# Two of four duos: transposes of H and tanh(H) summed in PSUM, silu written as the left operand, statistics from a second transpose

**Trace summary.** The page is one execution under the profiler, slowest core; times in us unless marked ns, Lnnn a source line. Parts: engine busy times, 40 slices in busy tenths (PEclk is TensorE's granted clock), DMA queues, the critical chain, the costliest instruction groups (busy, mean ns, idle before and its releaser), DMA issues.

```text
span 175.6 us, 3800 instructions; the slowest of 8 cores (171.8 to 175.6 us)
## 1 busy us (share of the span) xinstructions
PE 164.3 (94%) x1084; PEld 133.9 (76%) x1084; DVE 158.1 (90%) x665; ACT 140.4 (80%) x441; POOL 36.0 (21%) x103
## 2 busy tenths in 40 slices
PE   7687889999999999999999999999999999999970
PEld 7464878878777787888877778888888777787860
DVE  1974999999999999999999999999999999999990
ACT  3593338888899888888889988888888999888860
POOL 4106531211122222222112222222211122222220
PEclk9999999999999999999999999999999999999996
DMA  4710000000000000000000000000000000000003
GB/s 122 204 37 10 6 0 2 0 6 0 2 0 4 0 0 4 0 4 0 0 0 6 0 2 0 4 2 0 0 0 4 2 2 0 4 0 0 2 3 120
DMA packets 1893, 2.41 MB, mean 14 GB/s; under 512 B 208, under 2 KB 1104, under 8 KB 1872
## 3 DMA queue, kind: packets, MB, share of 16 engines
q1 hardware_dynamic: 1872, 2.16, 4.2%
HBM read 1.64 MB, written 0.52 MB: 12 GB/s over the span
## 4 chain that ended last, share of the span: by engine, by line
PE 80%; DVE 6%; DMA 5%; SPq 2%; ACT 2%; issue 1%; POOL 0%; DVEq 0%
PE ps L668 31%; PE ps L657 18%; PE ps L653 15%; PE ps L662 15%; DMA fb_row<-in_L_ffn_b 5%; DVE st L400 2%; ACT T L365 1%; SPq L246 1%; PE ps L609 1%; DVE factors_terms L427 1%; SPq L257 1%; DVE H L509 1%; DVE o_sb L561 1%; DVE root L434 1%; DVE x L499 0%
## 5 line engine op out<-in xcount | busy, mean ns | idle before, releaser
L668 PE MATMUL ps<-w_eff,g_t 128*128 128x128 f32 x480 | 61.2, 281 | 0.0
L668 PEld LDWEIGHTS ps<-w_eff,g_t 128*128 128x128 f32 x480 | 55.8, 192 | 1.9
L314 POOL TENSOR_TENSOR H<-V,b_row 128x128 f32<-128x128 f32 x58 | 26.1, 455 | 116.3 <-ACT V L382 116.3
L561 DVE SCALAR_TENSOR_TENSOR H<-ps,root,b_row 128x128 f32<-128x128 f32 x174 | 49.6, 341 | 0.0
L400 DVE BATCH_NORM_STATS2 st<-G 128x6 f32<-128x256 f32 x120 | 45.1, 424 | 4.4 <-ACT G L370 2.3
L365 ACT ACTIVATE T<-H 128x256 f32<-128x256 f32 x120 | 43.2, 407 | 4.8 <-DVE H L509 3.9
L657 PE MATMUL ps<-T,ident 128*128 128x256 f32 x120 | 41.8, 430 | 0.1
L653 PE MATMUL ps<-H,ident 128*128 128x256 f32 x120 | 38.6, 403 | 0.5 <-DVE H L509 0.5
L374 ACT COPY g_t<-ps 128x256 f32<-128x256 f32 x120 | 35.9, 396 | 0.0
L382 ACT ACTIVATE V<-ps,root 128x128 f32<-128x128 f32 x60 | 22.0, 367 | 15.0 <-PE ps L668 12.6
L662 PE MATMUL ps<-ident,G 128*128 128x128 f32 x240 | 32.3, 278 | 0.0
(11 more groups left out here) (49 smaller groups left out, 66.7 us busy)
## 6 DMA issues: line engine op xcount, KB each, us to landing
adj_in<-in_adj SPq DMA_DIRECT2D x2, 256.0 KB, 4.4
out<-o_sb SPq DMA_DIRECT2D x2, 256.0 KB, 3.5
x_in<-in_x SPq DMA_DIRECT2D x2, 128.0 KB, 3.0
x_in<-in_x SPq DMA_DIRECT2D x1, 256.0 KB, 5.1
gw_sb<-in_L_gnn_weight SPq DMA_DIRECT2D x1, 256.0 KB, 5.8
fw_sb<-in_L_ffn_W SPq DMA_DIRECT2D x1, 64.0 KB, 4.8
gb_row<-in_L_gnn_bias SPq DMA_DIRECT2D x1, 64.0 KB, 7.1
lnw_row<-in_L_ffn_ln_w SPq DMA_DIRECT2D x1, 64.0 KB, 8.2
```

The source lines that it names most:

```text
L314: nc.gpsimd.tensor_tensor((o_sb if final else H)[:, j, e], V[:, j, e], x1b[:, j, e] if final else b_row[:], ALU.add).then_inc(biased[g], 1)
L561: done = stt(out=(o_sb if final else H)[:, j, e], in0=result_ps(g), scalar=root_of(g), in1=x1b[:, j, e] if final else b_row[:], op0=ALU.mu ...
L668: last = nc.tensor.matmul(result_ps(j * DUO + e), g_t[:, j, e], w_eff[:], start=True, stop=True)
```

**Old kernel.**

| what | value |
|---|---|
| time, median of 3 executions | 177.14 us (176.79 to 177.47) |
| the profiled execution, span of its slowest core | 175.6 us |
| spans of the 8 cores | 171.8 to 175.6 us |
| TensorE busy | 164.3 us, 94% |
| VectorE busy | 158.1 us, 90% |
| ScalarE busy | 140.4 us, 80% |
| one of 30 steps (in the chain, 92.63 to 97.47 us) | 4.84 us |
| granted TensorE clock, slowest core | 0.992 |

**Task.**

```python
x = x + gnn(layernorm(x), adj)          # x, adj: (64, 128, 128)
# gnn: y[b,n] = sum over r in 1..4 of (adj == r) @ x @ weight[r], + bias
def step(h, _):
    h = h + 0.01 * tanh(h)
    h = h * sigmoid(h)                   # silu
    h = layernorm(h, ln_w, ln_b)
    h = einsum('bsc,dc->bsd', h, W) + b
    return h, None
x = x + scan(step, layernorm(x), length=30)
```

**Change tried.** For duos 0 and 2, TensorE no longer multiplies by the identity: it transposes H and then T of each graph and adds the two in the PSUM bank. ScalarE takes silu of that transposed sum and writes it straight to g_t, so these duos have no copy. TensorE transposes g_t back into the same bank, and VectorE takes the statistics of these duos from PSUM once that transpose is done. Duos 1 and 3 take the way that duos 1 and 2 took before. Of the graphs that ScalarE scales and GpSimd adds the bias to, 5 becomes 7, and the order of VectorE's results goes from 1, 0, 2, 4, 7, 6 to 1, 0, 2, 5, 4, 6.

```diff
-BY_ACT = (3, 5)
-
-SUM_BY_DVE = (1, 2)
-SUM_BY_PE = (0, 3)
+BY_ACT = (3, 7)
+
+SUM_BY_DVE = (1, 3)
+TURNED_FIRST = (0, 2)
...
             def silu(i, j):
+
                 act.wait_ge(sum_ready[j], i + 1)
-                source = u_ps[j] if j in SUM_BY_PE else U[:, j]
-                nc.scalar.activation(G[:, j], source, ACT.Silu, scale=1.0 / HSCALE).then_inc(silu_ready[j], 1)
+                turned_first = j in TURNED_FIRST
+                nc.scalar.activation(g_t[:, j] if turned_first else G[:, j], u_ps[j] if turned_first else U[:, j],
+                                     ACT.Silu, scale=1.0 / HSCALE).then_inc(silu_ready[j], 1)
...
-                for stage in (tanh, silu, copy_gt):
-                    for j in range(DUOS):
-                        stage(i, j)
+                for j in range(DUOS):
+                    tanh(i, j)
+                for j in range(DUOS):
+                    silu(i, j)
+                for j in SUM_BY_DVE:
+                    copy_gt(i, j)
...
-            def statistics(j, src):
-
-                nc.vector.bn_stats(st[:, j], src[:, j].rearrange("p g c -> p c g")).then_inc(
+            def statistics(j, values):
+
+                nc.vector.bn_stats(st[:, j], values.rearrange("p g c -> p c g")).then_inc(
                     stats_ready[j // PER_WAVE], 1)
...
             def g_stats(i, j):
-                dve.wait_ge(silu_ready[j], i + 1)
-                statistics(j, G)
+
+                if j in TURNED_FIRST:
+                    dve.wait_ge(turned[j], i + 1)
+                    statistics(j, gt_ps[j])
+                else:
+                    dve.wait_ge(silu_ready[j], i + 1)
+                    statistics(j, G[:, j])
...
                 root_step(n, 1, 3)
-                for g in (0, 2, 4, 7, 6):
+                for g in (0, 2, 5, 4, 6):
                     result(i, g)
...
-            def h_plus_tanh(i, j):
+            def turned_sum(i, j):
 
                 pe.wait_ge(h_ready[j], i + 1)
-                if i > 0:
-                    pe.wait_ge(gt_ready[j], i)
-                nc.tensor.matmul(u_ps[j], ident[:], H[:, j], start=True, stop=False)
+                for e in range(DUO):
+                    nc.tensor.matmul(u_ps[j][:, e], H[:, j, e], ident[:], is_transpose=True, start=(e == 0),
+                                     stop=False, skip_group_check=True)
                 if i == 0 and j == 0:
                     warm_up(WARM_BEFORE_STEPS)
                 pe.wait_ge(tanh_ready[j], i + 1)
-                nc.tensor.matmul(u_ps[j], ident[:], T[:, j], start=False, stop=True).then_inc(sum_ready[j], 1)
+                for e in range(DUO):
+                    last = nc.tensor.matmul(u_ps[j][:, e], T[:, j, e], ident[:], is_transpose=True, start=False,
+                                            stop=(e == DUO - 1), skip_group_check=True)
+                last.then_inc(sum_ready[j], 1)
 
             def turn(i, j):
+
                 pe.wait_ge(silu_ready[j], i + 1)
+                source = g_t if j in TURNED_FIRST else G
                 for e in range(DUO):
-                    last = nc.tensor.transpose(gt_ps[j][:, e], G[:, j, e], ident[:])
+                    last = nc.tensor.transpose(gt_ps[j][:, e], source[:, j, e], ident[:])
                 last.then_inc(turned[j], 1)
 
             def linear(i, j):
-                pe.wait_ge(gt_ready[j], i + 1)
+
+                if j in TURNED_FIRST:
+                    pe.wait_ge(silu_ready[j], i + 1)
+                else:
+                    pe.wait_ge(gt_ready[j], i + 1)
                 for e in range(DUO):
                     last = nc.tensor.matmul(result_ps(j * DUO + e), g_t[:, j, e], w_eff[:], start=True, stop=True)
                 last.then_inc(mm_ready[j], 1)
 
             for i in range(STEPS):
-                for j in SUM_BY_PE:
-                    h_plus_tanh(i, j)
-                for stage in (turn, linear):
-                    for j in range(DUOS):
-                        stage(i, j)
+                for j in TURNED_FIRST:
+                    turned_sum(i, j)
+                for j in range(DUOS):
+                    turn(i, j)
+                for j in range(DUOS):
+                    linear(i, j)
```

More of the change, by code:

```diff
@@ L446, in x_stats @@
                 dve.wait_ge(x_loaded[min(j, 2)], 16)
-                statistics(j, x_in)
+                statistics(j, x_in[:, j])
             def shift(w):
@@ L502, in x1_stats @@
                 dve.wait_ge(x1_ready[j], 1)
-                statistics(j, x1)
+                statistics(j, x1[:, j])
             def first_h(j):
```

**Outcome.** New time over old: 1.0687, so slower.

| | before | after |
|---|---|---|
| time, median | 177.24 us (4 runs) | 189.06 us (4 runs) |
| ratio, 95% interval | | 1.0687 (1.0614 to 1.0761) |
| span of the slowest core, profiled execution | 175.6 us | 186.7 us |
| one step | 4.84 us | 5.28 us |
| TensorE, VectorE, ScalarE busy, of 132 us inside the steps | 131.85, 127.59, 117.85 | 116.89, 118.48, 97.44 |

What follows compares the result with a forecast made beforehand. The prediction took TensorE and VectorE, both nearly full, as limits inside the steps. The added hop lengthens a step by about 0.42 us, 12.6 us over 30 steps: 177.1 + 12.6 = 189.7 us, predicted as 189.5 (182 to 195.5).

Steps and rivals of the forecast that it cites:

- the hop: Between ScalarE's silu and VectorE's first statistics: the wait until TensorE has transposed g_t back, 0.45 to 0.5 us a step.
- TensorE is relieved by 1.1 us a step: In TensorE's queue: eight transposes at 0.91 us replace identity products at 2.04 us, so 1.1 us less a step.
- The bound: On the gain inside a step: at most VectorE's 3% idle time, about 0.15 us, because VectorE keeps all its operations.
- The sum: TensorE's saving a step: 2.04 us of identity products against eight transposes at 0.114 us each, 0.91 us.
- the fixed part: Fixed part of the tanh product on TensorE, 0.70 us in the timeline against 0.55 in the chain: about 0.2 us.
- A step grows by 0.42 us: Whole step of the loop: from 4.84 to 5.26 us, which over 30 steps makes 12.6 us.
- Statistics from PSUM may add a little: VectorE's statistics of the changed duos, read from PSUM: may add a little time, no size given.
- The second sum: VectorE's sum, now of duo 3: waits for the last tanh but ends before g_t's transpose back; no size given.
- The way to the faster side: Rival: TensorE's full queue holds the loop through late products; relieved, a step takes 4.7 us, 173 us total; faster 0.13.

**Why the prediction was right, and what it missed.**

The prediction was 189.5 us (182 to 195.5); the time is 189.06 us, 6.9% above before. The main cause is one hop through TensorE. The statistics of duo 0, the first of VectorE's four, used to start 0.03 us after silu. They now wait for a pair of transposes, and start 0.53 us after it. That gap lies in a loop that closes once a step: statistics, roots, scaled result, four tanh, silu. With the old assignment of duos and graphs, the change ran in 189.90 us with the hop and in 175.56 us when the statistics of the two changed duos did not wait for the transpose: 14.3 us, or 0.48 us for each of 30 steps. Without the wait they are taken over g_t, which is not yet transposed back, so over the other axis: the same operations, but not the reference's result. That operand is not what saved the time, as the changed kernel with the wait kept and only the operand changed took 189.62 us.

- *TensorE is relieved by 1.1 us a step, which gives back at most VectorE's idle 0.15 us.* The bound held, the 1.1 us did not show. TensorE's busy time for a step fell by only 0.15 us, from 4.83 to 4.68. The sum priced each transpose at its 0.114 us in a full queue; in the changed kernel they come in pairs that wait for ScalarE or VectorE, and a pair alone takes 0.44 us. The queue is no longer full all the same (116.89 us busy of 132, against 131.85) in a kernel that is slower, so it was not the only limit. With the hop taken away and the old assignment the kernel took 0.9877 (0.9809 to 0.9944) of the time before, and a step in the middle 4.82 us against 4.84.
- *The hop costs 0.45 to 0.5 us.* Right, at the upper end: the gap grew by 0.50 us. The pair of transposes took 0.44 us, and 0.06 and 0.03 us went to the starts behind ScalarE and TensorE. The prediction rounded a difference of 0.70 and 0.55 us up to 0.2 us for the fixed part; as two transposes in a full queue take 0.23 us, the pair's 0.44 us leaves 0.21. The Trainium skill (TensorE: Matmul & The Clock Gate, Part 4: PE-mode transpose) gives about 275 ns for one 128 x 128 transpose of bf16 in a kernel's context. Here one of float32 took 300 ns in the median, and the pair 0.44 us.
- *A step grows by 0.42 us.* In the middle of the scan it grew by 0.44: 0.50 in the gap, less 0.04 from tanh to silu and 0.02 elsewhere. The prediction names no term that takes its 0.45 to 0.5 us for the hop down to 0.42, so that the total came within 0.5 us has some luck in it. From the first tanh to the last, 29 steps on, the time went from 146.2 to 158.0 us, a mean of 0.41 us, because two steps of the kernel before were longer (5.01 and 5.12 us) and the first step grew by less.
- *Statistics from PSUM may add a little.* They added nothing. One takes 424 ns from PSUM and 422 from SBUF, and the changed kernel with its statistics read from SBUF behind the same wait took 189.62 us. The Trainium skill (VectorE: DVE Perf Modes, The TRN2 errata) lists a fixed part of 120 cycles for PSUM against 58 for SBUF, by its 0.96 GHz an estimate of 65 ns more from PSUM. This trace doesn't show it for these statistics, and the measurement decides.
- *The second sum, now duo 3's, ends ahead of the transpose.* Right: it ends at 95.34 us, the transposes at 95.65.
- *The way to the faster side, that TensorE's queue really holds the loop.* What there was of it is the 1.2% by which the kernel without the hop was faster (0.6 to 1.9%, 2.4 us), and no run separates it from ScalarE's two copies less. The hop's 14.3 us outweighed it some six times over.

What the prediction didn't see is a second loop that comes with the reassignment (VectorE sums duo 3 in place of 2, ScalarE and GpSimd take graph 7 in place of 5). ScalarE's scaling of graph 7 waits for TensorE's very last product, and all tanh come behind it. Its price showed as soon as the hop was gone or half hidden: the changed kernel without the hop took 183.08 us, not the 179 expected (175.56 us with the old assignment), and with the statistics of duo 1 put ahead of those of duo 0 it took 182.95 us, both at 5.07 to 5.09 us a step. On the kernel before, the reassignment alone gave 193.70 us where 178 to 181 was expected, and in its chain the products by the identity stand in that loop as well (5.42 us a step). In the changed kernel it costs nothing (189.90 us with the old assignment against 189.06), as the hop's 5.28 us a step is the longer of the two. So the forecast stood, but a forecast of the repaired kernel, made from the same reading, would have been 4 us too low.

**What to carry to other kernels.**

Where two engines are both full in a loop, relieving one gives back only the idle time of the other; read the loop engine by engine and price every new wait in it by the gap between two rows, not by busy time. When a result gets its consumer through one more engine, put operations that don't need it first in the consumer's list: here a change of order alone gave back 6.1 of 11.8 us. And ask of each operation that is moved to another tile which place in the other engine's queue it now waits for: by the chain, graph 7 for graph 5 moved a wait by one duo of products, and on the old kernel the reassignment that holds it cost 9% with no work added.

**What the runs showed of the hardware.**

- A pair of 128 x 128 float32 transposes that stands between a ScalarE write and a VectorE read cost 0.53 us from the end of the one to the start of the other in the changed kernel. The pair itself is 0.44 us of it, although in the full queue of the kernel before eight transposes took 0.91 us, 0.114 us each.
- Statistics over 128 x 256 float32 take the same time from PSUM (424 ns) as from SBUF (422 ns). ScalarE's silu is shorter from PSUM than from SBUF: 369 against 410 ns in the changed kernel, 373 against 404 ns in the one before.
- TensorE's granted clock was 1.00, the 2.4 GHz level, over the 132 us in all eight kernels, although its busy time fell from 131.85 to 116.89 us and 16 of the 24 products and transposes of a step are now transposes (8 of 20 before); the slowdown owes nothing to the clock.
